# Joints between the stages of a Mamba, FFN, attention, FFN kernel: norms, h, attention's head and the output moved

**Profiler page.** One profiled execution on the slowest core, in us unless ns is written; L12 is line 12 of the kernel. 1 busy time (PEld: TensorE's weight loads), 2 busy tenths in 40 slices (PEclk: granted clock), 3 DMA queues, 4 the chain that ended last, 5 costly groups with the idle time before them and its releaser, 6 DMA issues. The chain is left out here.

```text
span 1070.4 us, 29741 instructions
## 1 busy us (share of the span) xinstructions
PE 955.4 (89%) x11909; PEld 581.4 (54%) x11909; DVE 911.6 (85%) x1750; ACT 753.7 (70%) x1653; POOL 760.8 (71%) x426
## 2 busy tenths in 40 slices
PE   6799999999999999999999999884577999995675
PEld 2455555555555555555555556552354666663354
DVE  6789999998999999989999999988994666665994
ACT  5879898898898988988989879842331555544341
POOL 1698998999999989999899899992451232221352
PEclk9799999999999999999999999997988999997697
DMA  5745445454544454534544445305700201000001
GB/s 191 269 140 169 147 135 171 139 162 144 163 154 151 134 174 144 178 121 166 159 145 137 171 142 164 121 21 129 153 12 1 40 3 22 2 2 1 0 2 39
DMA packets 69208, 120.88 MB, mean 113 GB/s; under 512 B 40008, under 2 KB 51088, under 8 KB 60048
## 3 DMA queue, kind: packets, MB, share of 16 engines
q1 hardware_dynamic: 69072, 118.98, 35.5%
HBM read 111.10 MB, written 6.29 MB: 110 GB/s over the span
## 5 line engine op out<-in xcount | busy, mean ns | idle before, releaser
L898 DVE TENSOR_TENSOR_SCAN hid<-decay,acc 128x256 f32<-128x256 f32 x1024 | 604.6, 663 | 40.7 <-PE acc L539 40.4
L993 POOL TENSOR_TENSOR prod<-hid,c_rep 128x1024 f32<-128x1024 f32 x256 | 600.5, 2377 | 43.7 <-DVE hid L898 32.6
L765 ACT ACTIVATE decay<-delta,a_neg 128x255 f32<-128x255 f32 x1024 | 428.2, 501 | 47.6 <-DVE hid L898 47.4
L539 PE MATMUL acc<-b_diag,du_t 64*64 64x256 f32 x4096 | 273.0, 382 | 15.5 <-DVE hid L898 12.2
L567 PE MATMUL ring<-prod,ident 64*64 64x256 f32 x4096 | 255.5, 379 | 2.2 <-POOL prod L993 2.2
L539 PEld LDWEIGHTS acc<-b_diag,du_t 64*64 64x64 f32 x4096 | 147.9, 134 | 124.3 <-DVE hid L898 55.0
L567 PEld LDWEIGHTS ring<-prod,ident 64*64 64x64 f32 x4096 | 151.9, 133 | 83.4 <-issue 22.7
L1823 POOL TENSOR_SCALAR_AFFINE_SELECT att_probs<-att_probs 128x512 f32<-128x512 f32 x64 | 40.8, 637 | 110.7 <-ACT att_probs L1868 110.7
L1868 ACT ACTIVATE att_probs<-acc 128x384 f32<-128x384 f32 x128 | 55.8, 488 | 55.5 <-PE acc L1618 55.5
L444 PE MATMUL ring<-xpad,diag_cw 64*64 64x512 f32 x512 | 60.4, 588 | 0.1
L1616 PE MATMUL acc<-att_qk 17*128 17x256 f32 x256 | 53.6, 426 | 0.5 <-ACT att_probs L1868 0.4
(11 more groups left out here) (178 smaller groups left out, 1277.9 us busy)
## 6 DMA issues: line engine op xcount, KB each, us to landing
c_rep<-c_rows SPq DMA_DIRECT2D x64, 1024.0 KB, 4.8
b_diag<-diag_rows SPq DMA_DIRECT2D x62, 512.0 KB, 3.8
diag_rows<-zeros SPq DMA_DIRECT2D x2, 2048.0 KB, 12.3
att_qk<-in_pos_q SPq DMA_DIRECT2D x4, 768.0 KB
att_qk<-in_pos_k SPq DMA_DIRECT2D x4, 768.0 KB
att_qk<-att_dense SPq DMA_DIRECT2D x24, 64.0 KB
resid<-in_x SPq DMA_DIRECT2D x4, 256.0 KB, 3.1
c_rows<-bc SPq DMA_DIRECT2D x64, 8.0 KB, 1.5
```

The costliest lines, as they stand in the source:

```text
L539: last = nc.tensor.matmul(inj[m * HALF:(m + 1) * HALF, K % 2, at:at + HALF * SG], du_t[rows, n % 2, e, chans:chans + HALF], b_diag[rows, K ...
L765: last = nc.scalar.activation(decay[:, K % DECAYS, s, 1:], delta[:, n % 2, h, e * SEQ + 1:(e + 1) * SEQ], ACT.Exp, scale=a_neg[:, lay(n) % ...
L898: last = nc.vector.tensor_tensor_scan(hid[:, K % HIDS, s, :], decay[:, K % DECAYS, s, :], rows[:, s, :], 0.0, ALU.mult, ALU.add)
L993: nc.gpsimd.tensor_tensor(prod[:, K // 2 % PRODS, h], hid[:, K % HIDS, :, :], c_rep[:, g, :, at], ALU.mult).then_inc(s_prod, 1)
```

**Old kernel.**

| | us |
|---|---|
| median of 3 runs (range) | 1073.54 (1072.06 to 1079.97) |
| profiled execution: time, span | 1072.09, 1070.4 |
| Mamba, VectorE's last residual add ends | 727.53 |
| first FFN, VectorE from first to last instruction | 727.97 to 808.45 |
| attention, the same | 808.84 to 982.05 |
| second FFN, the same | 982.47 to 1064.54 |
| busy over the span: PE, DVE, ACT, POOL | 955.4, 911.6, 753.7, 760.8 |
| mean granted TensorE clock | 0.954 |

**Task.**

```python
def fp4_quant_dequant(x):                      # blocks of 16 in the last dimension
    scale = jnp.maximum(jnp.max(jnp.abs(xb), axis=-1, keepdims=True) / 6.0, 1e-12)
    idx = jnp.searchsorted(_MID, jnp.abs(xb / scale))
    return (_GRID[idx] * jnp.sign(xb) * scale).reshape(shape)

def ffn(x, w_gate, w_up, w_down):              # 128 -> 352 -> 128
    h = silu(fp4_linear(x, w_gate)) * fp4_linear(x, w_up)
    return fp4_linear(h, w_down)

x = x + mamba(layernorm(x), ...)               # 4 layers, 16 states, scan over 256 tokens
x = x + ffn(layernorm(x), ...)
x = x + attention(layernorm(x), ...)           # 16 heads of 8, bias by position, causal softmax
x = x + ffn(layernorm(x), ...)
```

**Change tried.** The moments, reciprocal deviation and normalised values of the first three chunks are computed in the stage in front of each FFN (normalised by ScalarE instead of VectorE), in attention also the FP4 rounding of the second FFN's input. In the FFN the down product runs one step behind the turn of h, in two PSUM banks in turn, and the residual add one step later. The norms of attention's first two chunks, the turn of its chunk 0 and two of its four strip groups move into the drain of the first FFN. The output leaves in five pieces from the second FFN's own block.

```diff
 mamba_stage, scalar and vector ends:
+                for c in range(PAIRS - 1):
+                    norm.scalar_rstd(a, c)
+                for c in range(PAIRS - 1):
+                    norm.scalar_normalise(a, c)
...
+                for c in range(PAIRS - 1):
+                    ring.wait_read(v, "out", NPAIR - PAIRS + c)
+                    norm.vector_moments(v, c)
+                for c in range(PAIRS - 1):
+                    norm.vector_offset(v, c)
                 gating(NPAIR - 1)
                 add_out(NPAIR - 1)
 class Norm:
+    def scalar_normalise(self, a, c):
+        nc, core = self.core.nc, self.core
+        a.wait_ge(self.s_rstd, c + 1)
+        a.wait_ge(self.s_off, c + 1)
+        for i in range(c * CH_TILES, (c + 1) * CH_TILES):
+            last = nc.scalar.activation(core.normed[:, i, :], core.resid[:, i, :], ACT.Identity, bias=self.offset[:, i:i + 1],
+                                        scale=core.rstd[:, i:i + 1])
+        last.then_inc(self.s_norm, 1)
 ffn_stage (inputs: the second FFN, attention: the first):
+        early = CHUNKS - 1 if inputs else 0
...
+                    ends = [2, 4, 6, 7, 8]
+                    for i, (first, end) in enumerate(zip([0] + ends, ends)):
+                        sp.wait_ge(s_add, end)
+                        at = slice(2 * first, 2 * end)
+                        sp.dma_start(to[:, at, :], core.resid[:, at, :]).then_inc(s_out, 16)
+                    sp.wait_ge(s_out, 16 * len(ends))
... vector:
+                if early:
+                    norm.vector_moments(v, 3)
+                    norm.vector_offset(v, 3)
+                    x.vector_scales(v, 3)
+                else:
+                    x.vector_scales(v, 0)
+                    norm.vector_moments(v, 3)
+                    x.q.vector_exponent(v, 0)
+                    norm.vector_offset(v, 3)
+                    x.vector_scales(v, 1)
+                    x.q.vector_round(v, 0)
+                    x.q.vector_exponent(v, 1)
+                    x.vector_scales(v, 2)
+                    x.q.vector_round(v, 1)
...
-                    if k >= 4:
-                        add(k - 4)
+                    if attention and k == HSTEPS + 2:
+                        attention.norm.vector_normalise(v, 0)
+                    if k >= 5:
+                        add(k - 5)
+                    if attention and k == HSTEPS + 1:
+                        v.wait_ge(s_add, 2)
+                        attention.norm.vector_moments(v, 0)
+                if attention:
+                    v.wait_ge(s_add, 4)
+                    attention.norm.vector_moments(v, 1)
...
+                if attention:
+                    attention.norm.vector_normalise(v, 1)
+                    attention.wait(v)
+                    for g in range(2):
+                        attention.vector_strips(v, g)
... tensor:
-                    need(t, s_add, k)
+                    need(t, s_add, k - 1)
+                    if k == 1:
+                        t.wait_ge(s_xTc, CHUNKS)
...
-                            last = nc.tensor.matmul(down_bank[:, i * P:(i + 1) * P], ...
+                            last = nc.tensor.matmul(down_bank[k % 2][:, i * P:(i + 1) * P], ...
...
                         turn_h(k - 3)
-                        down(k - 3)
+                    if k >= 4:
+                        down(k - 4)
+                if attention:
+                    t.wait_ge(s_h, 2 * HSTEPS)
+                    attention.tensor_turn(t)
+                down(HSTEPS - 1)
+                if attention:
+                    attention.wait(t)
+                    t.wait_ge(s_silu, 2 * HSTEPS)
+                    t.wait_ge(s_xTc, CHUNKS)
+                    attention.tensor_strips(t, 0)
+                    t.wait_ge(s_add, HSTEPS)
+                    attention.tensor_strips(t, 1)
 attention_stage (ready(u, lag): the chunk whose step of this lag falls on unit u):
+                    if ready(u, 1) is not None:
+                        banks.wait_read(v, "proj", 2 * ready(u, 1) + 1)
+                        x.norm.vector_moments(v, ready(u, 1))
+                    if ready(u, 3) is not None:
+                        x.norm.vector_offset(v, ready(u, 3))
+                    if ready(u, 5) is not None:
+                        x.vector_scales(v, ready(u, 5))
+                    if ready(u, 7) is not None:
+                        x.q.vector_exponent(v, ready(u, 7))
+                    if ready(u, 9) is not None:
+                        x.q.vector_round(v, ready(u, 9))
... gpsimd: pool_normal at lag 6, pool_dequant at lag 10
... scalar: scalar_rstd at lag 2, scalar_normalise at lag 4, scalar_step at lag 8
```

More of the change, by code:

```diff
@@ L1011, with __init__, tiles, vector_moments @@
 HCOLS = 2 * FFN
+class Norm:
+    def __init__(self, core, tag):
+        self.core = core
+        self.offset = core.sb(f"{tag}_offset", [P, TILES])
+        self.s_stats, self.s_mom, self.s_log, self.s_rstd, self.s_off, self.s_norm = (
+            core.sem(f"{tag}_{n}") for n in ("stats", "moments", "logvar", "rstd", "offset", "normed"))
+    def tiles(self, c):
+        return slice(c * CH_TILES, (c + 1) * CH_TILES)
+    def vector_moments(self, v, c):
+        nc, core = self.core.nc, self.core
+        for i in range(c * CH_TILES, (c + 1) * CH_TILES):
+            last = nc.vector.bn_stats(core.stats[:, i, :], core.resid[:, i, :])
+        last.then_inc(self.s_stats, 1)
+        v.wait_ge(self.s_stats, c + 1)
+        for i in range(c * CH_TILES, (c + 1) * CH_TILES):
+            last = nc.vector.bn_aggr(core.meanvar[:, i, :], core.stats[:, i, :])
+        last.then_inc(self.s_mom, 1)
+    def scalar_rstd(self, a, c):
+        nc, core, at = self.core.nc, self.core, self.tiles(c)
+        a.wait_ge(self.s_mom, c + 1)
+        nc.scalar.activation(core.lnvar[:, at], core.meanvar[:, at, 1], ACT.Ln, bias=core.eps[:, :]).then_inc(self.s_log, 1)
+        a.wait_ge(self.s_log, c + 1)
+        nc.scalar.activation(core.rstd[:, at], core.lnvar[:, at], ACT.Exp, scale=-0.5).then_inc(self.s_rstd, 1)
+    def vector_normalise(self, v, c):
+        nc, core = self.core.nc, self.core
+        v.wait_ge(self.s_mom, c + 1)
+        v.wait_ge(self.s_rstd, c + 1)
+        for i in range(c * CH_TILES, (c + 1) * CH_TILES):
+            last = nc.vector.tensor_scalar(core.normed[:, i, :], core.resid[:, i, :], core.meanvar[:, i, 0:1],
+                                           core.rstd[:, i:i + 1], ALU.subtract, ALU.mult)
+        last.then_inc(self.s_norm, 1)
+    def vector_offset(self, v, c):
+        core, at = self.core, self.tiles(c)
+        v.wait_ge(self.s_mom, c + 1)
+        v.wait_ge(self.s_rstd, c + 1)
+        core.nc.vector.scalar_tensor_tensor(self.offset[:, at], core.meanvar[:, at, 0], -1.0, core.rstd[:, at], ALU.mult,
+                                            ALU.mult).then_inc(self.s_off, 1)
+    def scalar_normalise(self, a, c):
+        nc, core = self.core.nc, self.core
+        a.wait_ge(self.s_rstd, c + 1)
+        a.wait_ge(self.s_off, c + 1)
+        for i in range(c * CH_TILES, (c + 1) * CH_TILES):
+            last = nc.scalar.activation(core.normed[:, i, :], core.resid[:, i, :], ACT.Identity, bias=self.offset[:, i:i + 1],
+                                        scale=core.rstd[:, i:i + 1])
+        last.then_inc(self.s_norm, 1)
@@ L1081, in pool_dequant, with __init__, blocks, vector_scales @@
                                           ALU.mult).then_inc(self.s_dequant, 1)
+class Inputs:
+    def __init__(self, core, sb, norm):
+        self.core, self.norm = core, norm
+        self.q = Rounder(core, sb, "x", CH // BLK)
+        self.xq = sb("xq", [P, CHUNKS, CH])
+        self.normed = core.normed[:, :, :].rearrange("p t (b k) -> p (t b) k", k=BLK)
+    def blocks(self, c):
+        return self.normed[:, c * (CH // BLK):(c + 1) * (CH // BLK), :]
+    def vector_scales(self, v, c):
+        v.wait_ge(self.norm.s_norm, c + 1)
+        self.q.vector_scales(v, self.blocks(c), c)
+    def pool_normal(self, p, c):
+        p.wait_ge(self.norm.s_norm, c + 1)
+        self.q.pool_normal(p, self.blocks(c), c)
+    def pool_dequant(self, p, c):
+        self.q.pool_dequant(p, self.q.blocked(self.xq[:, c, :]), c)
 class Weights:
@@ L1125, in scalar, with ffn_stage @@
         return last
-def ffn_stage(core, tag, attention=None):
+def ffn_stage(core, tag, norm, inputs=None, attention=None, out=None):
     nc, ring, acc, ident = core.nc, core.ring, core.acc, core.ident
@@ L1136, in sb @@
             return core.sb(f"{tag}_{name}", shape, dt, stage)
-        xq = sb("xq", [P, 2, CH])
+        early = CHUNKS - 1 if inputs else 0
+        x = inputs or Inputs(core, sb, norm)
         xqT = sb("xqT", [P, 2, CH])
@@ L1174, in _ @@
                     attention.load(sp)
+                if out is not None:
+                    to = out.rearrange("b (c p) d -> p (b c) d", p=P)
+                    ends = [2, 4, 6, 7, 8]
```

(124 more changed lines are left out.)

103 lines of the change are left out of this document (28 added, 75 removed).

**Effect.** The edit saved 3.1% of the run time.

The changed kernel takes 1038.98 us (median of 4 runs, 1038.64 to 1041.14), the kernel before 1072.8 us (median of 4 runs): a ratio of 0.9688, 95% interval 0.9662 to 0.9713, so 33.8 us less by the medians. The heads of the profile's page after the change: span, busy times, TensorE's granted clock in 40 slices.

A forecast was written before the change was run, and what follows sets the result against it. No single engine was taken to bound the kernel where the change acts: each joint restarts a chain through all engines, and VectorE is nearly always busy mid-FFN. 6 + 9 + 15 + 7 + 2.5 - 4 = 35.5 us off 1073.5: 1038, range 1029 to 1050.

The forecast's parts named there:

- The second FFN's head: Second FFN's start: with three chunks quantised beforehand about 7 us stay of 18.5 to the first product, 12 us saved.
- The first FFN's head: First joint: moments fit VectorE's 4.57 us wait before the last gating, first FFN opens with the maximum at once, 6 us.
- Attention's head: Attention's start: chunk turned and two of four strip groups done inside the first FFN's drain, 9 us saved.
- Turning h ahead: Both FFNs: second bank takes TensorE's copy waits from drains, some half-clock stalls from steps; 2 us per drain, 1.5 per middle.
- The output: Kernel's end: the 5.5 us after the output's issue becomes one last small piece, 2.5 us saved.
- Attention's charge: Attention loop: three chunks' added work mostly hidden behind busy TensorE, 4 us charged for disturbed iterations.
- The strongest way to slower: Attention: 27 pieces each delay TensorE's ping-pong with ScalarE about 2.1 us, 57 us instead of 4, ending at 1091; slower 0.02.
- The rival reading: Whole kernel, posed with the experiments: half-clock time falls from about 98 to 64 us, worth up to 17; no chance given.

**Why the total was right, and where its terms were not.**

The forecast was 1038 us; measured were 1038.98. The main cause of the 31 us in the trace is that the second FFN, the first FFN and attention no longer begin with a chain of norm, rounding and projection behind the last add of the stage in front: their heads became 12.1, 4.8 and 6.8 us shorter, 23.7 us together; the steps and drains of the two FFNs gave 8.3 and the output 3.5, and attention took 4.3 back. With the second FFN's input alone put back into its stage the kernel took 1056.3 us: its head took 20.0 us again in place of 7.9, with VectorE busy in 18.96 of them, and its middle 3.6 us more.

- **The second FFN's head, forecast 12 us and 3 in its middle:** 12.1 and 3.7. It was sized by the first product, 18.5 us into the stage, against about 7 for the chain that stays; that chain took 6.0, and VectorE was what bound the head.
- **The first FFN's head, forecast 6 us:** 4.8. The moments did fit into VectorE's wait at Mamba's end (0.18 us later there). The miss is the part "behind VectorE's own work": from the first maximum to the first product 15.0 us became only 12.5, because the chain through GpSimd, ScalarE and TensorE is nearly as long, with VectorE's other work in it for only 0.9 us. VectorE now waits 2.19 us for GpSimd and 0.89 and 1.12 us for SiLU where it never waited.
- **Attention's head, forecast 9 us:** 6.8. With it put back alone, the head lengthened by 6.7 us. The second strip group, the change of blocks (TensorE stands 1.79 us) and the last two groups still follow the last add.
- **Turning h ahead, forecast 7 us (2 per drain, 1.5 per middle):** by before and after 0.8 and 3.3 us in the drains; with it put back alone 3.1 and 3.6 us there, but 0.0 and 0.6 in the middles. The middles were mis-sized: VectorE binds them (busy 40.1 of 42.0 us in the second FFN's before), and TensorE's stalls in them cost 0.6 us at most. The two readings of the first drain go with its granted clock, 0.92 before the change and 0.77 with the order put back.
- **The output, forecast 2.5 us:** 3.5, measured alone as well (1043.5 us with one transfer against 1040.0 with five pieces, on one chip). From the issue of the last piece to the end it is 2.3 us, where the forecast left some 3, and the issue comes 0.03 us behind the last add, not 0.34.
- **Attention's charge, forecast 4 us "for disturbed iterations":** this step failed although the size came out, 4.3 us. The moved work was sized about right (by estimate 4.7 us of VectorE and 2.4 of ScalarE for each chunk; attention's busy times with it and without it differ by 4.6 and 2.2), but it costs 0.2 us: attention takes 161.47 us without it and 161.67 with it. What costs is TensorE's clock: units 3 to 7 of attention's 64, ahead of the moved work, ran at half clock and lost 5.7 us, while the stretch behind the last unit, at a granted clock of 0.94 where it had been 0.56, took 1.6 us less. With the turn of h put back alone the clock stayed and attention took 157.6 us, with the moved work inside; why that order sets the clock of these units stays open.
- **The strongest way to slower, a whole iteration lost for each of 27 pieces:** did not happen at all; ScalarE and VectorE have that much slack in TensorE's loop.

That the time came within 1 us owes something to luck: attention's charge came out for another reason, and misses cancelled. By the two profiled executions the terms make 31.0 us where 35.5 were forecast: the heads were forecast 3.3 us too high, the turn of h and the middles 1.7, the output 1 too low; by the medians the gain is 33.8. The rival reading, that the gain is TensorE's longer time at the full clock, does not carry it: in the second FFN's head the granted clock was 0.61 with the change and 0.58 without, and the 12 us were there all the same. It has a part in the drains: in the second, two down products took 2.9 us before the change and with the turn of h put back, and one 2.62 with the change, where 1.5 or 1.6 is the time at the full clock. And it works against the change in attention.

The Trainium skill, page "TensorE: Matmul & The Clock Gate", section "What's actually happening", has the clock follow how busy TensorE has been, as watched in a window that runs freely and is not reset when a kernel starts. That a like stretch can be followed by either level agrees with it: 4.28 us busy of 6.00 stood ahead of the full clock before the change and of the half clock after it. But these traces do not show where that window stands, and the level went with the kernel and not with the execution: the clock fell in all six profiled executions with the down product one step behind the turn of h and in neither of the two without. That the window explains the fall is not shown.

The pieces of 128 KB landed 1.8 us after their issue (median of two) and the whole output of 1 MB 5.1 us after its own, all issued by SyncE. The Trainium skill, page "DMA: Bandwidth & Descriptors", section "Anatomy of one DMA — SWDGE (gpsimd) path", gives a transfer issued by GpSimd a fixed part of about 2.0 us and 436 GB/s beyond it. By estimate from it such a piece takes 2.3 us and the whole 4.4. The trace differs both ways on SyncE's transfers, and the measurement decides.

**What to carry to other kernels.**

Where stages are separated by a block and the next one opens with a norm, read from the trace which engine is busy in its head: where one engine is busy nearly all of it (18.9 of 19.5 us here), moving work out pays almost in full only until the chain through the other engines is the longer one (9.8 of 14.8 us), so size such a gain by that chain and not by the work removed. Work that is off the bound may go into a loop where another engine sets the pace: some 14 us of VectorE's work added 0.2 us to a loop in which TensorE was busy 98% of the time. Cut both traces at the same events before explaining a term: a charge that came out in size was paid for another reason.

**What the runs showed of the hardware.**

TensorE's clock fell to half in the middle of attention after two waits of 1.1 and 0.6 us, while the same two waits, with the same busy time around them, left it at full in the kernel before; it fell at the same units in six profiled executions of five kernels (in one of them a unit earlier), each time for 5.7 to 7.3 us of loss, and not in two others. The six have each down product one step behind the turn of h, the two do not; no run shows what connects this with the clock some 20 us later.

VectorE's rounding of h takes 0.88 us where GpSimd is still, and 2.03 us where it starts 0.1 us behind a scaling of GpSimd; both lines below are from the second drain of the changed kernel. It is so in all eight profiled executions: the 4 of 16 roundings that start behind such a scaling take 2.02 to 2.08 us, the 12 that meet none 0.88 to 0.89.

```profile
1028.44 1.38 POOL L1144 TENSOR_TENSOR ffn_hq<-ffn_h_value,ffn_h_scale 128x704 f32<-128x704 f32 x1 [2.25 <-DVE ffn_h_value L1139]
1028.54 2.03 DVE L1137 SCALAR_TENSOR_TENSOR ffn_h_value<-ffn_h_step,ffn_h_value 128x704 f32<-128x704 f32 x1
```

The Trainium skill, page "SBUF — State Buffer", section "SBUF: two separate sides", says that the port pair which VectorE and GpSimd share is an exclusive lock, held for a whole instruction. That fits: the 1.28 us that GpSimd still had to run and the 0.88 us make 2.16, against 2.03 measured. With the turn of h ahead, this is on the chain of the drain: GpSimd's next scaling waits for this rounding, and TensorE waits 0.99 us for that scaling.
